# A graph-attention kernel: attention weights transposed by DMA, and five wide GpSimd operations issued as four each

### What does this kernel compute?

```python
mask = adjacency_matrix.astype(jnp.float32) + jnp.eye(n, dtype=jnp.float32) > 0
x = node_features
for l in range(attn_w.shape[0]):
    si = x @ attn_w[l, :d]
    sj = x @ attn_w[l, d:]
    scores = si[:, :, None] + sj[:, None, :] + attn_b[l]
    scores = jnp.where(scores >= 0, scores, 0.2 * scores)
    scores = jnp.where(mask, scores, -jnp.inf)
    attn = jax.nn.softmax(scores, axis=-1)
    agg = jnp.einsum('bij,bjd->bid', attn, x)
    h = layernorm(x + agg, g1[l], beta1[l])
    ff = jax.nn.gelu(h @ W1[l] + b1[l], approximate=False) @ W2[l] + b2[l]
    x = layernorm(h + ff, g2[l], beta2[l])
return _layernorm(x0 + x)     # x0: the input
```

### What does the change do?

The four tiles of e1, the attention weights in 32-bit, used to be transposed by eight TensorE instructions into PSUM and split into pt_hi and pt_lo from there. Now ScalarE and VectorE split e1 itself into p_hi and p_lo, and two DMA transposes, issued on SyncE behind those of n_hi and n_lo, write pt_hi and pt_lo. In the loop p_high moves from behind gelu(u, 4) to behind g_high(u, 0), and p_low from behind gl(u, 3) to behind gl(u, 0). The other part: skip_scale, skip_shift, the two operations of new_x, and x_low on GpSimd, each one instruction on 128x1024, become four instructions on 128x256.

```diff
+            def transpose_p(w):
+                if w > 0:
+                    sp.wait_ge(s_agg, G * w)
+                sp.wait_ge(s_phi, w + 1)
+                sp.dma_start(pt_hi[:].rearrange("p t c n -> p (t c) n"), p_hi[:], transpose=True).then_inc(s_pthi, 16)
+                sp.wait_ge(s_plo, w + 1)
+                sp.dma_start(pt_lo[:].rearrange("p t c n -> p (t c) n"), p_lo[:], transpose=True).then_inc(s_ptlo, 16)
...
                 if u + 1 < U:
                     transpose_n(u + 1)
+                if u + 2 < U:
+                    transpose_p(u + 2)
...
             def aggregate(w, g):
                 if g == 0:
-                    pe.wait_ge(s_ptlo, w + 1)
+                    if w > 0:
+                        pe.wait_ge(s_y, T * w)
+                    pe.wait_ge(s_pthi, 16 * (w + 1))
+                    pe.wait_ge(s_ptlo, 16 * (w + 1))
                     pe.wait_ge(s_xlo, w + 1)
...
                 hidden(u, 4)
-                if agg_:
-                    p_transposes(u + 2)
                 project(u, 1)
...
             def p_high(w):
-                act.wait_ge(s_pt, w + 1)
+                act.wait_ge(s_exp, T * (w + 1))
                 if w > 0:
-                    act.wait_ge(s_agg, G * w)
-                act.activation(pt_hi[:].rearrange("p g c i -> p (g c i)"), xb[:], ACT.Identity).then_inc(s_pthi, 1)
+                    act.wait_ge(s_pthi, 16 * w)
+                act.activation(p_hi[:], e1[:].rearrange("p t n -> p (t n)"), ACT.Identity).then_inc(s_phi, 1)
...
                 gelu(u, 0)
                 g_high(u, 0)
+                if agg_ and u > 0:
+                    p_high(u + 2)
...
                 gl(u, 0)
+                if agg_ and u > 0:
+                    p_low(u + 2)
...
             def skip_shift(u):
                 b = nrm[u % NN][:]
-                pool.wait_ge(s_hb1, u + 1)
-                pool.tensor_tensor(b, b, across(shift1_row, layer(u)), ALU.add).then_inc(s_hb, 1)
+                for t in range(T):
+                    pool.wait_ge(s_hb1, T * u + t + 1)
+                    v = pool.tensor_tensor(b[:, t, :], b[:, t, :], shift1_row[:, layer(u), :], ALU.add)
+                v.then_inc(s_hb, 1)
...
             def x_low(w):
                 pool.wait_ge(s_xhi, w + 1)
-                pool.tensor_tensor(x_lo[:], x_home(w), x_hi[:], ALU.subtract).then_inc(s_xlo, 1)
+                for t in range(T):
+                    v = pool.tensor_tensor(x_lo[:, t, :], x_home(w)[:, t, :], x_hi[:, t, :], ALU.subtract)
+                v.then_inc(s_xlo, 1)
```

More of the change, by code:

```diff
@@ L113, in gnn_kernel @@
         e1 = sb("e1", [P, T, N], F32)
-        pt_hi = sb("pt_hi", [P, G, R, N], F16)
-        pt_lo = sb("pt_lo", [P, G, R, N], F16)
+        p_hi = sb("p_hi", [P, T * N], F16)
+        p_lo = sb("p_lo", [P, T * N], F16)
+        pt_hi = sb("pt_hi", [P, T, R, P], F16)
+        pt_lo = sb("pt_lo", [P, T, R, P], F16)
         x_hi = sb("x_hi", [P, T, D], BF16)
@@ L146, in gnn_kernel @@
         f2_bank = psum("f2_bank", [P, T, D], F32)
-        xb_pt = xb[:].rearrange("p (g c i) -> p g c i", g=G, c=R)
         xb_agg = xb[:].rearrange("p (t d) -> p t d", t=T)
@@ L179, in gnn_kernel @@
         s_rden = sem("s_rden")
-        s_pt = sem("s_pt")
+        s_phi = sem("s_phi")
+        s_plo = sem("s_plo")
         s_pthi = sem("s_pthi")
@@ L302, in _ @@
             load_w1(2)
+            transpose_p(0)
             load_adj(3)
@@ L313, in _ @@
                 load_w2(l)
+            transpose_p(1)
             transpose_n(0)
@@ L364, in aggregate @@
                     for i, (a, b, c) in enumerate(parts):
-                        mm = pe.matmul(xb_agg[:, g * R + r, :], a[:, g, c, r * P:(r + 1) * P], b[:, g * R + c, :],
+                        mm = pe.matmul(xb_agg[:, g * R + r, :], a[:, g * R + r, c, :], b[:, g * R + c, :],
                                        start=(i == 0), stop=(i == len(parts) - 1))
@@ L405, in _ @@
             scores(1)
-            p_transposes(0)
             pe.wait_ge(s_col, 48)
@@ L413, in _ @@
             scores(2)
-            p_transposes(1)
             shift_through_w1(2)
@@ L474, in exps @@
                 if w > 0:
-                    act.wait_ge(s_pt, w)
+                    act.wait_ge(s_plo, w)
                     act.wait_ge(s_rden, w)
@@ L547, in _ @@
             exps(0)
+            p_high(0)
             x_high(0)
-            p_high(0)
             act.wait_ge(s_col, 48)
@@ L554, in _ @@
             exps(1)
+            p_high(1)
             split_w2_high(0)
@@ L559, in _ @@
             store_mask(2)
-            p_high(1)
             leaky(2)
@@ L573, in iteration @@
                     exps(2)
+                    p_high(2)
                     x_high(2)
@@ L585, in iteration @@
                 gelu(u, 4)
-                if agg_:
-                    p_high(u + 2)
                 g_high(u, 4)
@@ L685, in p_low @@
             def p_low(w):
-                dve.wait_ge(s_pthi, w + 1)
-                dve.tensor_tensor(pt_lo[:].rearrange("p g c i -> p (g c i)"), xb[:],
-                                  pt_hi[:].rearrange("p g c i -> p (g c i)"), ALU.subtract).then_inc(s_ptlo, 1)
+                dve.wait_ge(s_phi, w + 1)
+                if w > 0:
+                    dve.wait_ge(s_ptlo, 16 * w)
+                dve.tensor_tensor(p_lo[:], e1[:].rearrange("p t n -> p (t n)"), p_hi[:], ALU.subtract)\
+                   .then_inc(s_plo, 1)
             def residual(w, g):
@@ L771, in _ @@
             make_mask(1)
+            p_low(0)
             row_max(1)
             negative_max(1)
-            p_low(0)
             for k in range(KD):
@@ L821, in iteration @@
                 gl(u, 3)
-                if agg_:
-                    p_low(u + 2)
+                if agg_ and u == 0:
+                    p_low(2)
                 if dots_:
@@ L856, in _ @@
             dve.wait_ge(s_n2, U)
-            dve.tensor_tensor(z, z, g2_row[:, L - 1:L, :].to_broadcast([P, T, D]), ALU.mult).then_inc(s_xa1, 1)
-            dve.wait_ge(s_xa1, U)
+            dve.tensor_tensor(z, z, g2_row[:, L - 1:L, :].to_broadcast([P, T, D]), ALU.mult).then_inc(s_xa1, T)
+            dve.wait_ge(s_xa1, T * U)
             dve.tensor_tensor(z, z, beta2_row[:, L - 1:L, :].to_broadcast([P, T, D]), ALU.add).then_inc(s_xa, 1)
@@ L879, in rstd @@
                     pool.tensor_tensor(nmr[i][:], nm[i][:], rs[i][:], ALU.mult).then_inc(s_nmr[i], 1)
-            def across(r, l):
-                return r[:, l:l + 1, :].to_broadcast([P, T, D])
             def skip_scale(u):
@@ L886, in skip_scale @@
                 pool.wait_ge(s_nlo, u + 1)
-                pool.tensor_tensor(b, b, across(g1_row, layer(u)), ALU.mult).then_inc(s_hb1, 1)
+                for t in range(T):
+                    pool.tensor_tensor(b[:, t, :], b[:, t, :], g1_row[:, layer(u), :], ALU.mult).then_inc(s_hb1, 1)
             def skip_shift(u):
                 b = nrm[u % NN][:]
-                pool.wait_ge(s_hb1, u + 1)
-                pool.tensor_tensor(b, b, across(shift1_row, layer(u)), ALU.add).then_inc(s_hb, 1)
+                for t in range(T):
+                    pool.wait_ge(s_hb1, T * u + t + 1)
+                    v = pool.tensor_tensor(b[:, t, :], b[:, t, :], shift1_row[:, layer(u), :], ALU.add)
+                v.then_inc(s_hb, 1)
             def new_x(w):
                 pool.wait_ge(s_n2, w + 1)
-                pool.tensor_tensor(x_home(w), x_home(w), across(g2_row, layer(w)), ALU.mult).then_inc(s_xa1, 1)
-                pool.wait_ge(s_xa1, w + 1)
-                pool.tensor_tensor(x_home(w), x_home(w), across(beta2_row, layer(w)), ALU.add).then_inc(s_xa, 1)
+                z = x_home(w)
+                for t in range(T):
+                    pool.tensor_tensor(z[:, t, :], z[:, t, :], g2_row[:, layer(w), :], ALU.mult).then_inc(s_xa1, 1)
+                for t in range(T):
+                    pool.wait_ge(s_xa1, T * w + t + 1)
+                    v = pool.tensor_tensor(z[:, t, :], z[:, t, :], beta2_row[:, layer(w), :], ALU.add)
+                v.then_inc(s_xa, 1)
             def final_sum(v):
```

### What does the profiler show before the change?

One profiled execution on the slowest core, in us unless ns is written; L12 is line 12 of the kernel. 1 busy time (PEld: TensorE's weight loads), 2 busy tenths in 40 slices (PEclk: granted clock), 3 DMA queues, 4 the chain that ended last, 5 costly groups with the idle time before them and its releaser, 6 DMA issues.

```text
span 1293.0 us, 25254 instructions
## 1 busy us (share of the span) xinstructions
PE 1229.6 (95%) x8736; PEld 872.9 (68%) x8736; DVE 1109.4 (86%) x3322; ACT 1028.5 (80%) x1847; POOL 781.9 (60%) x621
## 2 busy tenths in 40 slices
PE   4879999999999999999999999999999999999993
PEld 3646666767667777776776776777677677667762
DVE  7769999999988888888888888888899999997755
ACT  4377887888788888878888888888889998998763
POOL 2426576556646646655664665566577767767753
PEclk9689999999999999999999999999999999999997
DMA  8822332243121212111111212211232233222311
GB/s 283 243 58 74 82 75 58 72 87 72 33 38 38 26 34 42 25 34 31 37 25 34 42 26 34 41 26 42 50 75 79 78 74 72 79 59 63 82 50 66
DMA packets 151952, 82.00 MB, mean 63 GB/s; under 512 B 108176, under 2 KB 144016, under 8 KB 151824
## 3 DMA queue, kind: packets, MB, share of 16 engines
q1 hardware_dynamic: 149520, 76.19, 25.2%
q10 hardware_dynamic: 2304, 4.20, 1.0%
HBM read 42.62 MB, written 12.58 MB: 43 GB/s over the span
## 4 chain that ended last, share of the span: by engine, by line
PE 86%; POOL 5%; DVE 4%; ACT 2%; issue 2%; DMA 1%; ACTq 0%; SPq 0%; POOLq 0%; DVEq 0%
PE f_bank L390 36%; PE f_bank L378 35%; PE xb L365 9%; PE xb L354 3%; PE s_bank L344 2%; PE f_bank L399 1%; POOL nrm L892 1%; POOL nrm L887 1%; POOL rs L876 1%; POOL x_lo L907 1%; POOL w_lo L911 1%; DVE x_store L738 1%; DVE mask L641 1%; DVE g_lo L727 1%; DMA attn_b_row<-in_L_gnn_attn_b 1%
## 5 line engine op out<-in xcount | busy, mean ns | idle before, releaser
L390 PE MATMUL f_bank<-w_hi,g_hi 128*128 128x256 bf16 x1536 | 418.6, 273 | 8.1 <-DVE x_store L733 3.1
L390 PE MATMUL f_bank<-w_lo,g_hi 128*128 128x256 bf16 x1536 | 418.6, 273 | 0.0
L390 PE MATMUL f_bank<-w_hi,g_lo 128*128 128x256 bf16 x1536 | 418.6, 273 | 0.0
L887 POOL TENSOR_TENSOR nrm<-nrm,g_row 128x1024 f32<-128x1024 f32 x48 | 113.8, 2371 | 341.0 <-DVE n_lo L721 341.0
L521 ACT ACTIVATE g_hi<-f_bank 128x512 bf16<-128x512 f32 x384 | 227.8, 593 | 108.2 <-PE f_bank L390 104.7
L513 ACT ACTIVATE f_bank<-f_bank,b_col 128x512 f32<-128x512 f32 x384 | 252.4, 657 | 76.6 <-PE f_bank L378 71.3
L378 PE MATMUL f_bank<-nt_hi,w_hi 128*128 128x512 f16 x768 | 293.0, 382 | 12.2 <-DVE g_lo L727 11.9
L378 PE MATMUL f_bank<-nt_lo,w_hi 128*128 128x512 f16 x768 | 292.9, 381 | 0.0
L378 PE MATMUL f_bank<-nt_hi,w_lo 128*128 128x512 f16 x768 | 292.9, 381 | 0.0
L727 DVE TENSOR_TENSOR g_lo<-f_bank,g_hi 128x512 bf16<-128x512 f32 x384 | 260.3, 678 | 25.7 <-ACT g_hi L521 24.6
L630 DVE SCALAR_TENSOR_TENSOR junk<-x_store,attn_row 128x256 f32<-128x256 f32 x384 | 239.1, 678 | 8.6 <-DMA attn_b_row<-in_L_gnn_attn_b 8.6
(11 more groups left out here) (66 smaller groups left out, 2111.8 us busy)
## 6 DMA issues: line engine op xcount, KB each, us to landing
x_store<-in_x SPq DMA_DIRECT2D x16, 512.0 KB, 5.0
stage<-in_adj SPq DMA_DIRECT2D x16, 512.0 KB, 3.9
mask<-mask_store SPq DMA_DIRECT2D x32, 256.0 KB, 2.7
stage<-in_x SPq DMA_DIRECT2D x16, 512.0 KB, 3.9
out<-stage SPq DMA_DIRECT2D x16, 512.0 KB, 2.9
x_store<-in_L_gnn_W SPq DMA_DIRECT2D x6, 1024.0 KB, 12.0
mask_store<-mask ACTq DMA_DIRECT2D x16, 256.0 KB, 3.3
g_row<-in_L_gnn_g SPq DMA_DIRECT2D x2, 384.0 KB, 11.6
```

Of the source, the lines that this page charges most:

```text
L390: mm = pe.matmul(f2_bank[:, t, :], a[q % 3][:, t * P:(t + 1) * P], b[:, l, c, :], start=(c == 0 and i == 0 and t % 2 == 0), stop=(c == FC ...
L887: pool.tensor_tensor(b, b, across(g1_row, layer(u)), ALU.mult).then_inc(s_hb1, 1)
```

### What were the times without the change?

| what | value |
|---|---|
| time, median of 3 runs | 1294.37 us (1292.11 to 1294.61) |
| the profiled execution's own time | 1294.78 us |
| its span in the trace | 1293.0 us |
| TensorE matmul (PE) busy | 1229.6 us, 95% |
| VectorE (DVE) busy | 1109.4 us, 86% |
| ScalarE (ACT) busy | 1028.5 us, 80% |
| GpSimd (POOL) busy | 781.9 us, 60% |
| chain that ended last, by engine | PE 86%, POOL 5%, DVE 4%, ACT 2%, issue 2%, DMA 1% |

### Did it help?

Change in run time: +6.8%.

The changed kernel takes 1381.99 us (median of 4 runs, 1380.48 to 1384.5) against 1294.23 us: a ratio of 1.0684, with a 95% interval of 1.0663 to 1.0704. It is 88 us slower.

The account below looks back on a forecast made before the run. It took the chain through GpSimd to the last hidden block to bind once TensorE's transposes went: 46 units at 0.7 us, 32 us more, made about 1322 us, between 1262 and 1356; without another bound, near 1254 us.

Parts of the forecast that it names:

- the chain and its price per unit in the second layer: n_lo, GpSimd's scale, x_lo, shift, then rs, normalise2, g_lo, last hidden block: block starts about 0.7 us later per unit.
- 0.92 us of slack: Before the last hidden block: g_lo ends at 723.09 us, the block starts at 724.01.
- nine more instructions: Added by the split on the chain to the last hidden block: an estimated 1.4 to 1.9 us.
- the 0.87 us of TensorE's transposes: Eight attention-weight transposes in each unit's TensorE chain; removing them offers 40 us over 46 units, but uses up the slack.
- 0.2 us for every added instruction: GpSimd's cost per instruction whatever its width, from subtractions of 2,048 columns (4.07 us) and 1,024 columns (2.14 us).
- the 0.3 us allowed for a delay by p_high: On ScalarE, p_high moved ahead of n_high delays the chain's start by perhaps 0.3 us.
- 46 x 0.7 is 32 us more: All 46 units handled inside the loop lose about 0.7 us each at the last hidden block, giving about 1322 us.
- VectorE's p_low moves into a gap and costs little: On VectorE, p_low's new place falls in a gap, so its cost is little.
- I add nothing: New DMA transfers queue behind those of n_lo and land about when aggregation wants them: no time added.
- The other side: Narrow GpSimd operations cost little extra, most of the 0.87 us stays, kernel near 1268 us; faster by over 0.2%: 0.32.

### Why was the prediction wrong: the right chain, counted in the wrong units?

**The main cause.** The kernel is 88 us slower (1381.99 against 1294.23), mainly because five GpSimd operations of a unit became twenty, and those that lie on the ring of waits which sets the time of a unit made that ring longer than TensorE's work. The split alone, with the transposes left on TensorE, took 1348.35 us: 54 of the 88 us. The whole change with only scale, x_low and shift made wide again took 1325.61 us: 56 us back. The DMA transposes alone took 1313.82 us, 20 us more than before, because they lose 24 us by unit 4 and 5 in the third layer and give back 9 in the steady middle (units 11 to 32). The two parts alone add up to 74 us; most of the other 14 is that the transposes' saving (those 9 us) can't be collected while GpSimd sets the pace, and about 5 us more are lost in units 5 to 10, in the first layer.

**Right: the chain and its price per unit in the second layer.** The prediction followed a chain from VectorE's n_lo through GpSimd's scale, x_lo, shift and rs to VectorE's normalise2 and g_lo, which frees the PSUM bank for TensorE's last hidden block. It said that this chain had 0.92 us of slack ahead of that block, that nine more instructions would add 1.4 to 1.9 us, and that a unit would grow by about 0.7 us. From scale to rs it grew by 1.56 us (8.46 to 10.02), and a unit from 25.04 to 25.76 us. It said that the 0.87 us of TensorE's transposes would then bring nothing. They brought nothing: with the split alone a unit took 25.77 us. Without the split, and with the transposes of p issued ahead of those of n, a unit took 24.18 us, so the saving is real and was only hidden. That the 0.7 fits so closely is partly luck. It took 0.2 us for every added instruction, but scale grew by 0.45 us, x_lo by 0.97 and the rest by 0.14; the 0.3 us allowed for a delay by p_high did not show (scale starts 3.03 us behind the sum that ends the unit's feed-forward part before, 3.04 after); and its own terms, 1.4 to 1.9 and 0.3 less the slack of 0.92, add up to 0.8 to 1.3 us.

**Wrong: "46 x 0.7 is 32 us more".** The step that failed took one price for every unit. It held for units 11 to 32: 0.7 us a unit is 15 us there, and 15.9 were lost. In ten units of the third layer it is 7 us, and 27.8 were lost, 2.8 us a unit (25.04 to 27.83 on average), because the ring there goes on through new_x, the final sum and the final statistics to the next unit's first g_lo: the two operations of new_x, split as well, count there. The sum counted nine of the fifteen added instructions, those of scale, x_lo and shift, and put the six of new_x at nothing; in the middle of the kernel nothing near waits for them. With only new_x split, that layer lost 12.1 us against 4.6 with none split. The third layer and the start (below) make up about 44 of the 60 us by which the kernel came out above the forecast. Some 4 us more are a slip of the sum, since 1294 and 32 make 1326, not 1322.

**Wrong: "VectorE's p_low moves into a gap and costs little".** The gap, in front of the add that waits for TensorE, was read in the second layer. In the third layer p_lo's 1.13 us stand on the chain; with the DMA transposes alone, GpSimd wide, p_lo is on it too, and a unit there took 25.51 us instead of 25.04. In the first layer, where VectorE still makes masks, a unit took 26.57 us, against 25.77 with the split alone. Moving p_low to where VectorE waits for GpSimd made it worse, 1413.38 us: p_lo then delayed scale by 0.98 us. So p_low's own price is argued from the chain and these comparisons and not isolated by a run.

**Wrong: "I add nothing" for the transfers.** In the steady part that was nearly right: with the DMA transposes alone some units waited up to 0.8 us for pt_lo, and issuing p's transposes ahead of n's brought 10 us (1313.82 to 1303.69). At the start it was not. By unit 4 the kernel is 26.3 us late, and 24.4 us late with the DMA transposes alone, against 3.5 us with the split alone. With the DMA transposes alone the first two transposes of p_lo land in 9.0 and 5.5 us, where 3.3 us is the median; the third lands in 3.3 but is issued late, behind those of n, and its aggregation begins 19.4 us later than before. Issuing two weight loads behind the first transposes changed nothing (1314.84 us). This term was missing from the sum, and how it divides between slow transfers and the longer serial path is open.

**The other side.** The strongest way to a faster kernel was that narrow GpSimd operations cost little extra. They cost, by scale before and after, (2.79 - 2.33) / 3 = 0.15 us for each added instruction, and by x_lo, beside which VectorE's products ran, 0.32 us.

### What carries over to other kernels?

An engine that is busy 60% of the time can still set the pace: follow the ring of waits once around a unit, and count every instruction added to an engine on it at a cost read from the rows (here 0.15 to 0.32 us). Do so for each stage apart (the start, the first layer, the steady part, the last layer), since an operation that is off the ring in one can be on it in the next. Taking work off the bottleneck engine pays only if the second ring has slack, and work that stands in that ring's shadow is free to leave where it is.

### What did the runs show of the hardware?

In these traces a VectorE instruction that reads two SBUF operands and a GpSimd instruction hold each other up, and either may lose. Before the change one of VectorE's four products for the attention scores took 2.56 us beside a wide GpSimd addition, where the median is 0.42. With narrow GpSimd operations four products took 0.8 to 0.9 us each instead, so the split did spread VectorE's waits; VectorE then waited 3.3 us in the same unit for rs, so nothing came of it. p_lo (VectorE's subtraction that makes the low half of the attention weights), moved beside scale, lengthened scale from 2.79 to 3.77 us.
